# Window attention with group norm: values from split centred pixels in three fp32r passes, made beside keys and queries and moved by DMA

### What does this kernel compute?

```python
def _gn(v, G=32, eps=1e-5):                       # group norm, 4 channels a group
    g = v.reshape(B_, G, C_ // G, H_, W_)
    m = mean(g, axis=(2, 3, 4)); s = var(g, axis=(2, 3, 4))
    return ((g - m) / sqrt(s + eps)).reshape(v.shape)

# x: (8, 128, 224, 224); windows of 7 x 7 (N = 49 tokens), 4 heads of 32 channels
xw  = windows of _gn(x)                           # 1024 windows an image
qkv = einsum('bcxy,oc->boxy', xw, w_qkv)
q, k, v = split(qkv)                              # each (windows, 49, 4, 32)
scores = einsum('bnhd,bmhd->bnmh', q, k) * 32 ** -0.5
attn = softmax(scores)                        
out  = einsum('bnmh,bmhd->bnhd', attn, v)
out  = einsum('bchw,oc->bohw', out, w_proj)
x = x + out
```

### Which lines change?

Values are now made from the split pixels as well. The pixels are centred (the group's mean is taken away) before they are split, so that neither keys and queries nor values need a bias: `w_high` and `w_low` have all three weight matrices. The split tiles are stored with windows padded to 64 tokens; keys and queries use 50 tokens of each window, 400 columns in place of 392. ScalarE makes a centred copy and the high part; GpSimd subtracts one from the other. Values of a unit are made in the same step as its keys, queries and scores, copied to one of three buffers, and moved by a DMA that ScalarE issues to one of two buffers that the attended matmuls read. The order on TensorE is keys and queries, attended values of the unit four before, scores, values, projection. The last sum of the denominator goes from GpSimd to VectorE. The statistics are aggregated in two parts, the first 26 strips while the last ones still come in.

```diff
-    WARM_COUNT, WARM_COEF = 14, 12
+    WARM_COUNT, WARM_MEAN, WARM_COEF = 10, 3, 2
...
 # GpSimd
             def low_part(u):
-                pool.wait_ge(s_xh, u + 1)
-                pool.tensor_tensor(xn_low[:, u % RING, :], unit_pixels(u), plain(xn_high[:, u % RING, :]),
-                                   ALU.subtract).then_inc(s_low, 1)
+                if u > 0:
+                    pool.wait_ge(s_xc, u)
+                    pool.wait_ge(s_xh, u + 1)
+                    values_moved(u - 4)
+                    pool.tensor_tensor(unit_part(xn_low, u), by_window(centred[:, :]),
+                                       plain(unit_part(xn_high, u)), ALU.subtract).then_inc(s_low, 1)
...
-            steps([(normalise_attention, -2), (next_low_part, 3), (sum_halves, 0), (sum_heads, 0)])
+            steps([(low_part, 1), (sum_halves, -1), (normalise_attention, -2)])
...
 # ScalarE
+                act.activation(unit_part(xn_high, u), by_window(unit_pixels(u)), ACT.Identity,
+                               bias=minus_mean[:, :]).then_inc(s_xh, 1)
...
+            def centre(u):
+                    act.activation(centred[:, :], unit_pixels(u), ACT.Identity,
+                                   bias=minus_mean[:, :]).then_inc(s_xc, 1)
...
-            def normalise(u):
-                loaded(u)
-
-                need(act, s_v_ps, 2 * (u - RING + 1))
-                act.activation(unit_tokens(u), by_window(unit_pixels(u)), ACT.Identity,
-                               scale=coef[:, 0:1], bias=coef[:, 1:2]).then_inc(s_xn, 1)
...
+            def move_values(u):
+                if u < NUNIT - 1:
+                    act.wait_ge(s_q_ps, 2 * (u + 1) + 1)
+                else:
+                    act.wait_ge(s_last_v, 2)
+                need(act, s_o_ps, u - RING + 1)
+                act.dma_start(values[:, u % RING, :, :],
+                              values_made[:, u % VALS, :, :]).then_inc(s_val[u % RING], 16)
...
-            steps([(copy_attended, -4), (copy_second_k, 0), (copy_second_v, -3), (copy_first_k, 1),
-                   (next_high_part, 2), (copy_first_q, 1), (exp, -1), (copy_second_q, 1),
-                   (copy_first_v, -2), (normalise, -1)])
+            steps([(copy_first_k, 0), (copy_first_q, 0), (centre, 1), (copy_second_q, 0),
+                   (copy_second_k, 0), (next_high_part, 1), (copy_attended, -4), (move_values, -2),
+                   (exp, -1), (copy_first_v, 0), (copy_second_v, 0)])
...
 # TensorE
+                high = xn_high[:, u % RING, o * OCT:(o + 1) * OCT, 0:N + 1]
+                low = xn_low[:, u % RING, o * OCT:(o + 1) * OCT, 0:N + 1]
...
             def project_v(u, o, ps):
                 for a in range(PAIRS // 2):
                     w = o * OCT + 2 * a
-                    mm = pe.matmul(ps[:, a * C:(a + 1) * C],
-                                   xn[:, u % 2, w:w + 2, :].rearrange("p j n -> p (j n)"),
-                                   w_qkv[:, 2 * C:3 * C], start=True, stop=True)
+                    high = xn_high[:, u % RING, w:w + 2, :].rearrange("p j n -> p (j n)")
+                    low = xn_low[:, u % RING, w:w + 2, :].rearrange("p j n -> p (j n)")
+                    to = ps[:, a * C:(a + 1) * C]
+                    pe.matmul(to, high, w_high[:, 2, :], start=True, stop=False)
+                    pe.matmul(to, high, w_low[:, 2, :], start=False, stop=False)
+                    mm = pe.matmul(to, low, w_high[:, 2, :], start=False, stop=True)
                 return mm
...
             def scores(u):
-
-
-                if u == NUNIT - 1:
-                    pe.wait_ge(s_odd, 1).then_inc(s_odd, -1)
+                pe.wait_ge(s_even, 1).then_inc(s_even, -1)
+                pe.wait_ge(s_odd, 1).then_inc(s_odd, -1)
...
-                for stage, offset in ((attend, -4), (second_v, -3), (second_k, 0), (project, -4),
-                                      (first_k, 1), (first_q, 1), (scores, 0), (second_q, 1),
-                                      (first_v, -2)):
+                for stage, offset in ((first_k, 0), (first_q, 0), (second_q, 0), (second_k, 0),
+                                      (attend, -4), (scores, 0), (first_v, 0), (second_v, 0),
+                                      (project, -4)):
...
 # VectorE
+                if n == EARLY:
+                    dve.wait_ge(s_bn, EARLY)
+                    aggregate(mv_early[:, :], 0, EARLY).then_inc(s_early, 1)
...
-            dve.bn_aggr(mv[:, :], bn[:, :, :].rearrange("p a t -> p (a t)")).then_inc(s_mv, 1)
+            aggregate(mv_late[:, :], EARLY, STRIPS).then_inc(s_early, 1)
...
+            def sum_heads(u):
+                dve.wait_ge(s_half, u + 1)
+                need(dve, s_r, u)
+                dve.tensor_tensor(den[:, :], half[:, 0, :], half[:, 1, :],
+                                  ALU.add).then_inc(s_den, 1)
...
-            steps([(reciprocal, -2), (max_of_heads, 0), (subtract_max, 0), (add_residual, -3)])
+            steps([(max_of_heads, 0), (subtract_max, 0), (add_residual, -4), (sum_heads, -1),
+                   (reciprocal, -1)])
```

More of the change, by code:

```diff
@@ L41, in window_attention_groupnorm_kernel @@
     EXPS = 4
+    VALS = 3
+    EVEN = OCT * (N + 1)
     assert NUNIT * UTOK == PIXELS and STRIPS * STRIP == PIXELS and STRIPS == 2 * SLOTS
-    WARM_COUNT, WARM_COEF = 14, 12
-    DEV, SPREAD, GROUP_STEPS = 1, 2, 4
-    COEF_STEPS = 2
+    EARLY = 26
+    EARLY_SHARE, LATE_SHARE = EARLY / STRIPS, (STRIPS - EARLY) / STRIPS
+    WARM_COUNT, WARM_MEAN, WARM_COEF = 10, 3, 2
+    LATE_STEPS = 4
+    DEV, SPREAD, MINUS_MEAN, GROUP_STEPS = 3, 4, 5, 6
     ctx = ExitStack()
@@ L60, in window_attention_groupnorm_kernel @@
         w_proj = sb("w_proj", [P, C])
[L61 to L66, removed]
+        w_high = sb("w_high", [P, 3, C], FP32R)
+        w_low = sb("w_low", [P, 3, C], FP32R)
+        mv_early = sb("mv_early", [P, 2])
+        mv_share = sb("mv_share", [P, 2])
+        mv_late = sb("mv_late", [P, 2])
         mv = sb("mv", [P, 2])
+        apart = sb("apart", [P, 1])
+        between = sb("between", [P, 1])
+        var = sb("var", [P, 1])
         minus_mean = sb("minus_mean", [P, 1])
@@ L126, in window_attention_groupnorm_kernel @@
         s_p = sem("projected")
+        s_val = [sem(f"values_moved{i}") for i in range(RING)]
+        s_last_v = sem("last_values_copied")
         s_low = sem("unit_low_ready")
-        s_xn = sem("unit_normalised")
         s_even = sem("even_bank_copied")
@@ L145, in plain, with unit_part @@
             return ap.bitcast(FP32)
+        def unit_part(split, u):
+            return split[:, u % RING, :, 0:N]
         def octet_pixels(g):
@@ L214, in _, with values_moved @@
         def _(pool):
-            pool.memset(xn[:, :, :, N:], 0.0).then_inc(s_pad, 1)
+            pool.memset(plain(xn_high[:, :, :, N:]), 0.0).then_inc(s_pad, 1)
+            pool.memset(plain(xn_low[:, :, :, N:]), 0.0).then_inc(s_pad, 1)
             pool.memset(keys[:, :, UTOK:], 0.0).then_inc(s_pad, 1)
             pool.memset(minus_half[:, :], -0.5).then_inc(s_pad, 1)
-            pool.wait_ge(s_pad, 3)
-            def low_part(u):
-                pool.wait_ge(s_xh, u + 1)
-                pool.tensor_tensor(xn_low[:, u % RING, :], unit_pixels(u), plain(xn_high[:, u % RING, :]),
-                                   ALU.subtract).then_inc(s_low, 1)
[L226 to L233, removed]
+            pool.wait_ge(s_pad, 4)
+            pool.wait_ge(s_c, GROUP_STEPS)
+            pool.tensor_tensor(coef[:, :], gvar[:, :], minus_half[:, :], ALU.pow).then_inc(s_cp, 1)
+            def values_moved(u):
+                if u >= 0:
+                    pool.wait_ge(s_val[u % RING], 16 * (u // RING + 1))
+            def low_part(u):
+                if u > 0:
[4 more added lines that the diff above has]
+                                       plain(unit_part(xn_high, u)), ALU.subtract).then_inc(s_low, 1)
             def sum_halves(u):
@@ L271, in high_part, with projected @@
                 loaded(u)
[L273 to L277, removed]
+                need(act, s_v_ps, 2 * (u - RING + 1))
+                act.activation(unit_part(xn_high, u), by_window(unit_pixels(u)), ACT.Identity,
+                               bias=minus_mean[:, :]).then_inc(s_xh, 1)
+            act.wait_ge(s_c, MINUS_MEAN)
+            high_part(0)
             act.wait_ge(s_w, 48)
             act.wait_ge(s_cp, 1)
[L281 to L284, removed]
+            act.activation(w_high[:, :, :].rearrange("p a c -> p (a c)"), w_qkv[:, :],
+                           ACT.Copy, scale=coef[:, :]).then_inc(s_wh, 1)
+            def centre(u):
+                if u > 0:
+                    loaded(u)
+                    if u > 1:
+                        act.wait_ge(s_k_ps, 2 * (u - 1) + 1)
+                    act.activation(centred[:, :], unit_pixels(u), ACT.Identity,
+                                   bias=minus_mean[:, :]).then_inc(s_xc, 1)
             def next_high_part(u):
```

(86 more changed lines are left out.)

56 lines of the change are left out of this document (23 added, 33 removed).

### Where does the old version spend its time?

One profiled execution on the slowest core, in us unless ns is written; L12 is line 12 of the kernel. 1 busy time (PEld: TensorE's weight loads), 2 busy tenths in 40 slices (PEclk: granted clock), 3 DMA queues, 4 the chain that ended last, 5 costly groups with the idle time before them and its releaser, 6 DMA issues. The chain is left out here.

```text
span 675.1 us, 40119 instructions; the slowest of 8 cores (666.6 to 675.1 us)
## 1 busy us (share of the span) xinstructions
PE 567.2 (84%) x18466; PEld 478.6 (71%) x18466; DVE 511.1 (76%) x392; ACT 450.1 (67%) x642; POOL 529.9 (78%) x265
## 2 busy tenths in 40 slices
PE   0000067799999999999999999999999999999995
PEld 0000056678888888888888888888888888888873
DVE  3778846677888777777777778778888887777872
ACT  0000017678878888788877888888888888888761
POOL 0002006798999999999999999999999999999893
PEclk9999969999999999999999999999999999999997
DMA  8999800011333333333333333311111111111112
GB/s 244 327 339 330 302 2 3 3 52 34 93 87 85 83 96 95 95 95 96 96 95 96 95 95 95 96 48 48 50 48 48 48 48 48 48 48 48 48 52 97
DMA packets 12565, 65.01 MB, mean 96 GB/s; under 512 B 1392, under 2 KB 2288, under 8 KB 12528
## 3 DMA queue, kind: packets, MB, share of 16 engines
q1 hardware_dynamic: 12528, 64.56, 30.9%
HBM read 38.86 MB, written 25.69 MB: 96 GB/s over the span
## 5 line engine op out<-in xcount | busy, mean ns | idle before, releaser
L254 POOL TENSOR_TENSOR att<-expd,rden 128x1568 f32<-128x1568 f32 x64 | 226.9, 3546 | 1.2 <-DVE rden L554 1.2
L222 POOL TENSOR_TENSOR xn_low<-pixels,xn_high 128x784 fp32r<-128x784 f32 x64 | 119.3, 1865 | 85.8 <-ACT xn_high L274 85.8
L554 DVE RECIPROCAL rden<-den 128x392 f32<-128x392 f32 x64 | 166.0, 2594 | 0.3
L559 DVE TENSOR_TENSOR pixels<-ps_out,pixels 128x784 f32<-128x784 f32 x64 | 62.4, 975 | 116.9 <-PE ps_out L474 116.9
L240 POOL TENSOR_TENSOR half<-expd 128x784 f32<-128x784 f32 x64 | 119.1, 1860 | 3.2 <-ACT expd L340 2.4
L538 DVE TENSOR_REDUCE smax<-ps_scores 128x392 f32<-128x1568 f32 x64 | 110.9, 1733 | 12.2 <-PE ps_scores L445 12.2
L545 DVE TENSOR_TENSOR expd<-smax,ps_scores 128x1568 f32<-128x1568 f32 x64 | 114.4, 1787 | 2.2
L445 PEld LDWEIGHTS ps_scores<-queries,keys 32*64 32x64 f32 x8192 | 92.5, 130 | 20.9 <-issue 20.5
L445 PE MATMUL ps_scores<-queries,keys 32*64 32x49 f32 x8192 | 101.2, 228 | 3.5 <-issue 2.2
L474 PE MATMUL ps_out<-att_out,w_proj 128*128 128x392 f32 x256 | 96.4, 500 | 1.7 <-PEq L471 1.7
L340 ACT ACTIVATE expd<-expd 128x1568 f32<-128x1568 f32 x64 | 96.6, 1510 | 0.4 <-DVE expd L545 0.4
(11 more groups left out here) (46 smaller groups left out, 795.9 us busy)
## 6 DMA issues: line engine op xcount, KB each, us to landing
pixels<-x SPq DMA_DIRECT2D x47, 784.0 KB, 20.2
out<-pixels SPq DMA_DIRECT2D x31, 784.0 KB, 5.4
pixels<-x SPq DMA_DIRECT2D x4, 196.0 KB, 22.0
out<-pixels SPq DMA_DIRECT2D x2, 392.0 KB, 2.7
w_qkv<-w_qkv_t SPq DMA_DIRECT2D x1, 192.0 KB, 8.3
w_proj<-w_proj_t SPq DMA_DIRECT2D x1, 64.0 KB, 8.3
group<-group_mean SPq DMA_DIRECT2D x1, 64.0 KB, 8.4
```

The source lines that it names most:

```text
L222: pool.tensor_tensor(xn_low[:, u % RING, :], unit_pixels(u), plain(xn_high[:, u % RING, :]), ALU.subtract).then_inc(s_low, 1)
L254: pool.tensor_tensor(att[:, u % RING, :, :], expd[:, u % EXPS, :, :], rden[:, u % 2, :].unsqueeze(1).broadcast_to([P, NH, PN]), ALU.mult). ...
L554: dve.reciprocal(rden[:, u % 2, :], den[:, u % 2, :]).then_inc(s_r, 1)
```

### How long did it take before?

| | before |
|---|---|
| median of 3 runs | 677.01 us |
| the profiled execution, its time | 676.95 us |
| its span | 675.1 us |
| PE busy | 567.2 us (84%) |
| DVE busy | 511.1 us (76%) |
| ACT busy | 450.1 us (67%) |
| POOL busy | 529.9 us (78%) |

### Did it help?

The kernel now needs 18.8% more time.

The changed kernel took 803.62 us (median of 4 runs) against 677.04 us before (median of 4), a ratio of 1.1875 with a 95% interval of 1.1846 to 1.1904. One run of the kernel before, 725.68 us, and one run of an experiment, 795.29 us with the cores of one die some 50 us behind the other's, were in a slower state, and neither the ratio nor any comparison uses them.

The account below looks back on a forecast made before the run. TensorE was taken to set the pace, busy all the time at the full clock. From 677 us, 9 for the steps, 4 for the start and 4 for the filling came off, giving 660 us, range 640 to 692.

Parts of the forecast that it names:

- a step of 8.4 to 8.5 us: Steady pipeline: a step falls from about 8.6 us, saving 0.1 to 0.2 us in some 60 steps, 6 to 12 us.
- the price of a short pass: Values on TensorE: an fp32r pass of 128 columns takes 0.065 to 0.07 us, priced from passes of 392 columns.
- the 1.6 of the forecast: Values on TensorE: 24 fp32r passes of 128 columns take 1.6 us a step, in place of 1.96, an estimate.
- The rival: Values on TensorE: unhidden weight loads, 0.12 us each, make the step 9.7 us, the kernel near 735; slower by over 2%: 0.22.
- the 8 us that the start and the filling were to give: Before the steady part: about 4 us saved at the start and 3 to 5 us in filling, summed as 4 and 4.
- The filling was forecast 3 to 5 us shorter: Filling the pipeline: 3 to 5 us saved, as GpSimd was in the way and values wait for no normalised pixels.
- an idle of 0.15 us in a step: TensorE between first keys and second queries: ScalarE's copy there leaves it idle for perhaps 0.15 us.
- the 4 us forecast: Start, last count to first keys, 9.4 us before: short late aggregation and missing bias save about 4 us.
- GpSimd no longer limits: Steady step: GpSimd, 96% busy before, gives away 1.03 us of its step and stops limiting.

### Why was the prediction wrong?

The forecast was 660 us, faster, from a step of 8.4 to 8.5 us and a shorter start and filling. (A step is the time from one unit of 16 windows to the next in the long even part of the run; there are 64 units.) The kernel took 803.62 us against 677.04, with a step of 9.88 us in place of 8.61.

**Main cause: the 24 fp32r passes that now make the values of a unit.** With them alone turned back to plain fp32 matmuls, the changed kernel took 720.07 us in place of 803.62; with them alone put in the old kernel, that took 740.33 us in place of 674.99. That is 84 us of the 127 lost in the one case and 65 us in the other. They cost more than the plain matmuls, not less. At the full clock a pass starts every 0.111 us and the 24 take 2.73 us; the plain fp32 matmuls took 1.89 (the forecast had 1.96, as it counted both halves of a unit at the price of the first).

**The step that failed: the price of a short pass.** It was worked out as its 128 columns at 2.4 GHz and 0.015 us on top, 0.065 to 0.07 us, from passes of 392 columns that start every 0.18 us. With 64 moving columns in place of 128 a pass still started every 0.112 us; with 64 stationary columns and 128 moving ones it started every 0.06 us. So a pass of this kernel costs the larger of two things, its stream and the load of the next stationary side. The stream is about one cycle for each moving column: from 128 columns at 0.06 us to 392 at 0.18 us it grows by some 0.45 ns a column, and a cycle at 2.4 GHz is 0.42 ns. For 128 columns of fp32r the load is about 256 cycles, an estimate from the 0.213 us between two passes at the 1.2 GHz level; at 2.4 GHz the 0.111 us are 266 cycles. The passes of 392 and 400 columns hide the load, which is why the matmuls of keys and queries could not show it. A plain fp32 matmul leaves two records. At 392 columns (the projection) they started 0.35 us apart, twice as far as fp32r passes of that length, so each streams about two cycles a column, and at 128 columns, where they started 0.12 us apart, the stream is as long as the load and hides it. That last part is a reading of the rows; what shows the load are the two runs with halved sides. The Trainium skill, on the page "TensorE: Matmul & The Clock Gate", section "LDWEIGHTS (loading the stationary operand)", puts a load at the number of its columns over 1.2, in ns, whatever the number of rows; by that, an estimate, it is 107 ns for 128 columns and 53 ns for 64. At the full clock this case agrees, with 0.111 and 0.06 us. At the lower level of the clock a pass started every 0.21 us, so there the load followed the clock, and the measurement decides.

**The right price alone would not have made the kernel faster.** With 64 stationary columns the values of a unit took 1.50 us, close to the 1.6 of the forecast, and the kernel took 714.17 us, not 660. So of the 144 us between forecast and measurement some 89 go with the price of the passes, and some 54 stay: the order's cost in a step, and the filling and the end of the pipeline, all told below.

**The rival was priced right for a step and wrong for the kernel.** The prediction named this very way to the other side: a load that the short stream can't hide, 0.12 us a pass, 2.9 us for the values, a step of 9.7 us. Measured were 0.111, 2.73 and 9.88. But it ended at 735 us: 60 steps at the full clock add some 66 us to 677, and the 8 us that the start and the filling were to give are still taken off. Between the eighth and the last scores the span grew by 70 us, and by 63 us outside: from the first to the eighth scores 99.4 us in place of 59.6, and behind the last scores 50.2 in place of 26.7. In those parts TensorE stood at its lower clock for long (0.70 granted from 100 to 200 us, against 1.00 in the kernel before, and 0.57 behind the last scores, against 0.85), and there the values of one unit take 5.1 us.

**The filling was forecast 3 to 5 us shorter and grew by 40.** The argument was that GpSimd would be out of the way. It was, at 41% busy in place of 83% from 100 to 200 us, and that was worth nothing: VectorE's wait for scores grew from 12.2 to 91.5 us over the whole run, so it was TensorE that the units waited for. The first units already pay: from the first to the second scores 11.6 us pass in place of 5.5, and 8.6 with plain values, as the values are now made between a unit's scores and the next unit's keys. Beside that TensorE stopped more. Its stops put down to issue, up to 3.04 us long, add up to 12.7 us from 100 to 200 us, against 4.2 in the kernel before, where the longest was 1.24; they came with the new order, for with plain values in that order they are 13.1 us, and with the passes in the old order 4.6. In the changed kernel the clock fell four times in that stretch, each time within 2 us behind such a stop of 1.5 us or more. With the passes alone it fell twice behind stops of 1.32 and 1.21 us, where the kernel before had stops as long as the latter and kept its clock, so the stops alone do not decide. No run separates the stops, the clock and the order of the work.

**The end has a cause that is not the load.** Behind the last scores the changed kernel stops for 10.7 us put down to issue; with 64 stationary columns, where a pass costs 0.06 us, the stops are 10.8 us and that part still took 48.0 us; with plain values, which are 8 matmuls in place of 24, there are none and it took 33.4. So the stops go with the number or the place of the instructions and not with their price. What sets their length is open.

**The two halves of the change add up to more than their sum.** In the old order the passes cost 63 us of the span; the rest of the change with plain values costs 43 (718.3 against 675.1); together it is 128. Of the 22 us that are left over 9 are at the end, 5 in the filling, 5 in the even part (44 and 20 against 70) and 3 in the start. From 100 to 200 us the granted clock was 0.88 with either half and 0.70 with both.

**The new order costs TensorE more than was allowed for it.** The prediction took an idle of 0.15 us in a step. With values at 1.50 us the step was 8.64 us, not 8.4 to 8.5. Without its values a step takes 7.14 us there, 7.15 in the changed kernel and 7.10 with plain values, and took 6.72 before, so the order costs about 0.4. Of this 0.26 us are TensorE's wait before the second queries, whose PSUM bank ScalarE must copy first; the attended values, with scores right behind them, take 1.51 us from their start to that of the scores, and took 1.32 with other matmuls behind them. The split is read from the timelines, and no run isolates it.

**What was right.** From the last count to the first keys 5.1 us pass in place of 9.4, the 4 us forecast. GpSimd no longer limits, and neither does VectorE: moving the denominator's last sum back to GpSimd, with plain values, changed 720.07 us to 719.2.

**Ruled out:** the traffic of the moved values. With 64 KB in place of 512 KB for each unit the kernel took 801.77 us.

### What carries over to other kernels?

A matmul's price has a load beside its stream, and a row of long matmuls shows only the stream: before fp32r passes of 128 columns are priced from passes of 400, take the larger of the stream and the load (here a pass with 128 stationary columns started every 0.111 us at the full clock, with 64 or 128 moving ones). When such a stage grows, price it also in the filling and at the end of the pipeline, where the clock may be at its lower level and TensorE may stop: here 63 of 128 us were lost there. An engine that is relieved gives nothing back as long as another one that is as busy keeps, or gets more of, its work.

### What did the runs show of the hardware that had not been expected?

- Streaming less made the kernel slower. With 64 moving columns in place of 128 the passes started as far apart as before, TensorE was busy for 97.9% of the time by the records, but the granted clock was 0.91 from 400 to 500 us, against 1.00, and the kernel took 839.84 us against 803.62. In the fall that was looked at, at about 545 us, TensorE had been busy without a gap for the 2.4 us of passes before it, and the projection behind it took 2.96 us in place of 1.56. Why the clock fell is open.
- The denominator's last sum, 128x392 on VectorE with both inputs in SBUF (the on-chip memory), took between 0.56 and 3.87 us. The view of that line in the changed kernel (its columns: count, then duration in ns as least, median, most):

```profile
L593 DVE TENSOR_TENSOR den<-half x64: 556/1308/3869, 115.0 to 772.6; 128x392 f32<-128x392 f32 x64
```

  The longest stretch out while GpSimd works: the one of 3.87 us began at 772.57 and GpSimd's multiplication, 3.50 us long, at 772.51. On GpSimd the same sum took 1.03 us each time in the kernel before. The Trainium skill, on the page "SBUF — State Buffer", section "Who interferes with whom", says that a VectorE instruction with two inputs in SBUF contends with a GpSimd instruction that reads SBUF; the trace agrees.
- TensorE stopped for up to 3.04 us in the middle of a unit's 128 score matmuls, put down to issue. In each of four stretches around such stops that were looked at, 4 to 6 us long, the queue for instructions moved one block of 16 KB. In the kernels with the new order the longest stop was 2.4 to 3.5 us, and in the filling of those with the old order 1.2 and 1.3 us. With the moves of the values made small the longest was still 2.43 us. What sets their length is open.
